# A body of the step loop cut at another place, and two norms made one

## The diff under test

A body now begins with the fourth sum of its step, instead of the route of the step before and the third sum. It goes on with the second half of the GNN, the norms, the first and second sum of the next step, the first half of that step's GNN, a part of the third sum, and the route of its own step at the end. The sums are all cut into parts between the tiles; the slots are gone and each engine has a plain list. GpSimd's moments for tiles and sends are three batches apart, counted from the third window, instead of two, and their cap lies one window later. Its wait for the last add of a step stands behind the batch's gathers instead of ahead of them. The table of tiles has two halves, for a body and the next. The preparation of the weights is spread over three bodies of six pieces instead of two of eight.

The two norms in a row (of the residual stream's sum `y`, and of that result again) become one: `t = (y - mean) * rstd(y)` and its second norm are computed as one apply of `y`, the root being seeded with `v * (1 + EPS) + EPS * EPS` of the variance `v` of `y`, instead of `v + EPS`.

```diff
-SLOTS = 32
+PIECES = 6
-APART = 2
-PARTS = ((12, 2), (15, 2), (18, 2), (21, 3), (24, 4), (28, None))
+APART = 3
+OPEN = 3
-def rsqrt_seed(dve, chain, y, var, tmp):
+def rsqrt_seed(dve, chain, y, var, tmp, scale=1.0, shift=EPS):
-    dve.tensor_scalar(ve, var, EPS, None, ALU.add).then_inc(chain, 1)
+    dve.tensor_scalar(ve, var, scale, shift, ALU.mult, ALU.add).then_inc(chain, 1)
...
-                dve.tensor_copy(cap[:, 0:STEPS - 1], upto[:, 1:STEPS, 0])
+                dve.tensor_copy(cap[:, 0:STEPS - 1], upto[:, 1:STEPS, 1])
...
GpSimd, at each batch:
-                        with pool.If(pool.snap(last_out) > 0):
-                            tile_added()
...
                         gather_batch(g)
+                        with pool.If(pool.snap(last_out) > 0):
+                            tile_added()
...
TensorE:
+            def body(b, s):
+                tiles = not prepares(b)
+                if tiles:
+                    pe.wait_ge(tab_pe, 1)
+                    pe.sem_inc(tab_pe, -1)
+                sum_part(4 * b + 3, 1, 4, True, False)
+                sum_part(4 * b + 3, 1, None, False, True)
+                if tiles:
+                    turn_tile(0)
                 turn_z(1, mB, mB_free)
                 gnn1(1, mB, mB_free)
+                if tiles:
+                    expert_in(0, s)
                 gnn2(1, mB, mB_free)
+                if tiles:
+                    turn_tile(1)
+                    expert_out(0)
+                    expert_in(1, s)
+                sum_part(4 * b + 4, 0, 1, True, False)
+                if tiles:
+                    turn_tile(2)
+                sum_part(4 * b + 4, 0, 4, False, False)
+                if tiles:
+                    expert_out(1)
+                    expert_in(2, s)
+                sum_part(4 * b + 4, 0, None, False, True)
...
+                sum_part(4 * b + 5, 1, None, False, True)
+                if tiles:
+                    turn_tile(4)
+                    expert_out(3)
+                turn_z(0, mB, mB_free)
+                if tiles:
+                    expert_in(4, s)
+                gnn1(0, mB, mB_free)
+                if tiles:
+                    turn_tile(5)
+                    expert_out(4)
+                    expert_in(5, s)
+                gnn2(0, mB, mB_free)
+                sum_part(4 * b + 6, 0, 1, True, False)
+                if tiles:
+                    turn_tile(6)
+                    expert_out(5)
                 turn_x(0, mA, mA_free)
                 turn_x(1, mB, mB_free)
+                if tiles:
+                    expert_in(6, s)
+                route()
+                sum_part(4 * b + 6, 0, 1, False, False)
+                if tiles:
+                    turn_tile(7)
+                    expert_out(6)
+                rank_rows()
+                if tiles:
+                    expert_in(7, s)
+                    pe.sem_inc(tab_free, 1)
+                sum_part(4 * b + 6, 0, None, False, True)
+                if tiles:
+                    expert_out(7)
...
ScalarE:
                 apply(t, r, applied)
-                apply(t, y, applied)
                 store_y(b)
-                apply(rows, t, scaled)
+                apply(rows, y, scaled)
...
VectorE:
                 moments(y)
-                deviations_1()
-                deviations_2()
-                second_moments()
-                deviations_1()
+                deviations_1(1.0 + EPS, EPS * EPS)
                 deviations_2()
```

More of the change, by code:

```diff
@@ L594, in steps @@
             first_step()
+            body(0, 1)
             body(1, 0)
@@ L702, in _ @@
                         gather_batch(g)
+                        with pool.If(pool.snap(last_out) > 0):
+                            tile_added()
+                            pool.reg_mov(last_out, 0)
+                            pool.nop()
             with pool.If(pool.snap(last_out) > 0):
@@ L833, in turn_z @@
             def turn_z(p, bank, free):
-                pe.wait_ge(z_ready, 1 if p == 0 else 2)
-                pe.sem_inc(z_ready, -(1 if p == 0 else 2))
+                pe.wait_ge(z_ready, 2)
+                pe.sem_inc(z_ready, -2)
                 pe.wait_ge(free, 1)
@@ L944, in expert_out @@
                 ins.then_inc(f2_ready, 1)
[L946 to L955, removed]
             def first_step():
@@ new lines, in body @@
+                if tiles:
[3 more added lines that the diff above has]
+                if tiles:
+                    turn_tile(3)
+                sum_part(4 * b + 5, 1, 1, True, False)
+                if tiles:
+                    expert_out(2)
+                    expert_in(3, s)
+                sum_part(4 * b + 5, 1, 4, False, False)
+                sum_part(4 * b + 5, 1, None, False, True)
+                if tiles:
+                    turn_tile(4)
+                    expert_out(3)
@@ L977, in first_step @@
                 turn_x(1, mB, mB_free)
-            def body(b, s):
+                if tiles:
[6 more added lines that the diff above has]
+                rank_rows()
+                if tiles:
+                    expert_in(7, s)
+                    pe.sem_inc(tab_free, 1)
+                sum_part(4 * b + 6, 0, None, False, True)
@@ L1017, in body, with more_tiles @@
-                if isinstance(b, int) and b == FFN_FROM - 1:
                     pe.wait_ge(weights_ready, 1)
                     pe.sem_inc(weights_ready, -1)
-            def more_tiles(count, beside):
+            def more_tiles(count, s, beside):
                 pe.wait_ge(tab_pe, 1)
@@ L1025, in more_tiles @@
                 for m in range(count):
-                    expert_in(m)
+                    expert_in(m, s)
                     beside()
@@ L1036, in last_body @@
                 k = WINDOWS - 1
[L1037 to L1058, removed]
+                sum_part(k, 1, OPEN, True, False)
+                more_tiles(NT, 1, lambda: sum_part(k, 1, 1, False, False))
+                more_tiles(FLUSH, 0, lambda: sum_part(k, 1, 1, False, False))
                 sum_part(k, 1, None, False, True)
@@ L1068, in tail @@
                 pe.sem_inc(batch_used, G)
-                route()
-                rank_rows()
-                more_tiles(TAIL, lambda: None)
+                more_tiles(TAIL, 1, lambda: None)
             steps(pe, first_step, body, tail)
@@ L1145, in rows_are_sent, with load_tile @@
             def rows_are_sent(steps_so_far):
-                act.wait_ge(sent, steps_so_far * (16 * 2 * WPS))
-            def load_tile(m):
-                act.reg_load(at_row, tab[0:1, 0, m:m + 1])
+                if not (isinstance(steps_so_far, int) and steps_so_far == 0):
+                    act.wait_ge(sent, steps_so_far * (16 * 2 * WPS))
+            def load_tile(m, s):
+                act.reg_load(at_row, tab[0:1, s, 0, m:m + 1])
                 at = act.snap(at_row, min_val=0, max_val=XS_ROWS - P)
@@ L1183, in scale_out @@
                 act.sem_inc(ys_ready, 1)
[L1185 to L1202, removed]
             def store_y(b):
@@ L1227, in prepare @@
             def prepare(b, n):
[L1228 to L1232, removed]
+                m = b * PIECES + n
+                if m == 0:
+                    act.wait_ge(stage_free, 1)
+                    act.sem_inc(stage_free, -1)
+                if m < NPIECES:
                     weight_load(m)
[L1234 to L1237, removed]
+                if 0 < m <= NPIECES:
+                    weight_hi(m - 1)
+                if m == NPIECES:
                     act.wait_ge(stage_free, 2)
@@ L1253, in first_step, with body @@
                 norm_x(0, 0, 1)
-                copy_zT(mA, mA_free)
-                relu_a(0, mA, mA_free)
+                copy_zT(mB, mB_free)
+                relu_a(0, mB, mB_free)
+            def body(b, s):
+                tiles, prep = not prepares(b), prepares(b)
+                if tiles:
+                    act.wait_ge(tab_act, 1)
+                    act.sem_inc(tab_act, -1)
+                    load_tile(0, s)
+                    load_tile(1, s)
+                    high_tile(0)
+                if prep:
+                    prepare(b, 0)
+                act.wait_ge(xw_free, 1)
+                act.sem_inc(xw_free, -1)
+                load_x(b + 1, s)
@@ L1256, in first_step @@
                 copy_zT(mB, mB_free)
                 relu_a(1, mB, mB_free)
-                norm_x(1, 1, 0)
+                if tiles:
+                    gelu(0, s)
+                    load_tile(2, s)
+                    high_tile(1)
+                norm_x(b + 1, s, 0)
+                if tiles:
+                    scale_out(0)
+                if prep:
+                    prepare(b, 1)
                 y_is_free()
+                if tiles:
+                    gelu(1, s)
+                    load_tile(3, s)
+                    high_tile(2)
@@ L1260, in first_step @@
                 apply(t, r, applied)
-                apply(t, y, applied)
```

(250 more changed lines are left out.)

123 lines of the change are left out of this document (19 added, 104 removed).

## What the kernel has to compute

```python
def gnn(h, edge_index):                       # h = layernorm(x)
    agg = segment_sum(h[src], dst)
    z = (1.0 + eps) * h + agg
    z = relu(z @ W1 + b1) @ W2 + b2
    return relu(layernorm(z + h) * gamma + beta)

def ffn(x):                                   # x = layernorm(x), 8 experts, the best two of each row
    xn = layernorm(x) * gamma + beta
    top_vals, top_idx = top_k(xn @ Wr + br, 2)
    w = softmax(top_vals)
    return sum(w[e] * (gelu(xn @ W1[e] + b1[e]) @ W2[e] + b2[e]) for e in top_idx)

x = x + gnn(layernorm(x), edge_index)
x = x + ffn(layernorm(x))
```

## Baseline

| | before |
|---|---|
| device time, median of 3 runs (lowest to highest) | 3410.24 us (3402.22 to 3416.93) |
| the profiled execution: its time, its span | 3409.51 us, 3407.2 us |
| TensorE matmul busy | 1976.7 us (58%) |
| VectorE busy | 1484.5 us (44%) |
| ScalarE busy | 1000.8 us (29%) |
| GpSimd busy | 2180.3 us (64%) |
| gathers into the ring (L631): count, mean | 1568, 998 ns |
| GpSimd waiting for the places of the rows (L653, before L637), whole span | 320.4 us, 25 times |
| GpSimd waiting for a finished tile (L646, before L647), whole span | 148.2 us, 43 times |
| one apply of a norm to 128x256 (L1136, t from y), median | 589 ns |
| statistics of 128x256 (L1446, of t), median | 409 ns |

### One profiled run, no edit

The page is one execution under the profiler, slowest core; times in us unless marked ns, Lnnn a source line. Parts: engine busy times, 40 slices in busy tenths (PEclk is TensorE's granted clock), DMA queues, the critical chain, the costliest instruction groups (busy, mean ns, idle before and its releaser), DMA issues. The chain is left out here.

```text
span 3407.2 us, 69778 instructions
## 1 busy us (share of the span) xinstructions
PE 1976.7 (58%) x12257; PEld 1253.5 (37%) x12258; DVE 1484.5 (44%) x4657; ACT 1000.8 (29%) x2493; POOL 2180.3 (64%) x2013
## 2 busy tenths in 40 slices
PE   0144366666666676666665666565556364468726
PEld 0022244444444444434443444343333141245414
DVE  6745555454455544454444544442515142122231
ACT  5312233333333332333322332231212030024213
POOL 3465436655566765667667777777777777777622
PEclk9976688888878887888887888786868585579858
DMA  7534324433344443444444444444444343445422
GB/s 242 178 117 127 112 72 99 100 82 95 96 102 99 109 100 91 104 107 116 101 101 112 116 108 114 115 114 110 124 99 124 96 116 108 115 117 115 84 57 33
DMA packets 275740, 368.42 MB, mean 108 GB/s; under 512 B 99227, under 2 KB 215835, under 8 KB 275103
## 3 DMA queue, kind: packets, MB, share of 16 engines
q0 software_dynamic: 115824, 261.68, 30.6%
q10 hardware_dynamic: 71134, 66.90, 6.8%
q1 hardware_dynamic: 88144, 33.36, 3.8%
HBM read 273.96 MB, written 87.82 MB: 106 GB/s over the span
## 5 line engine op out<-in xcount | busy, mean ns | idle before, releaser
L631 POOL DMA_INDIRECT ring<-normed_rows,idx_now x1568 | 1565.1, 998 | 547.1 <-issue 430.0
L798 PE MATMUL psum<-ring,onehot 128*128 x1968 | 658.2, 479 | 827.2 <-PEq L794 804.0
L798 PEld LDWEIGHTS psum<-ring,onehot 128*128 x1968 | 214.2, 109 | 1214.3 <-issue 1124.6
L925 PE MATMUL psum<-xhi,w1hi 128*128 128x128 f16 x1720 | 416.5, 251 | 177.1 <-PEq L919 174.3
L647 POOL DMA_INDIRECT out<-ys,node x215 | 359.6, 1673 | 220.6 <-POOLq L646 148.2
L1164 ACT ACTIVATE g<-psum,fb1s 128x128 f32<-128x128 f32 x860 | 245.2, 368 | 831.8 <-ACTq L1162 827.1
L637 POOL DMA_INDIRECT routed_rows<-rows,pos x200 | 202.1, 1011 | 373.7 <-POOLq L653 320.4
L925 PE MATMUL psum<-xlo,w1hi 128*128 128x128 f16 x1720 | 409.0, 247 | 0.0
L925 PE MATMUL psum<-xhi,w1lo 128*128 128x128 f16 x1720 | 406.6, 245 | 1.2
L1378 DVE TENSOR_TENSOR onehot<-iota_k,dst_f 128x512 f32 x492 | 341.2, 695 | 140.8 <-DVEq L1375 132.2
L1621 DVE TENSOR_TENSOR hid_lo<-g,hid_hi 128x512 f16<-128x512 f32 x215 | 149.3, 694 | 425.9 <-DVEq L1620 418.1
(11 more groups left out here) (204 smaller groups left out, 2689.8 us busy)
## 6 DMA issues: line engine op xcount, KB each, us to landing
tile_in<-routed_rows ACTq DMA_DIRECT2D x215, 136.0 KB, 2.3
ring<-normed_rows,idx_now POOLq DMA_INDIRECT x1568
xin<-in_x SPq DMA_DIRECT2D x10, 1280.0 KB, 8.7
normed_rows<-pair SPq DMA_DIRECT2D x10, 1280.0 KB
xw<-in_x ACTq DMA_DIRECT2D x25, 512.0 KB, 3.9
out<-y ACTq DMA_DIRECT2D x25, 512.0 KB
ys<-in_ffn_W ACTq DMA_DIRECT2D x16, 512.0 KB, 3.9
idx_now<-in_src_cols SPq DMA_DIRECT2D x398, 2.0 KB
```

The lines of the kernel that those rows point to most:

```text
L631: pool.indirect_dma_start(ring[:, (g * U + j) * 2 * D:(g * U + j + 1) * 2 * D], None, table, bass.IndirectOffsetOnAxis(ap=idx_now[:, g, j: ...
L798: ins = pe.matmul(agg(bank), onehot[:, bass.ds(at + j * P, P)], ring[:, bass.ds(row + j * 2 * D, 2 * D)], start=start and j == 0, stop=False)
L925: ins = pe.matmul(f1(m)[:, c * P:(c + 1) * P], w[:, bass.ds(here, P)], v[:, k * P:(k + 1) * P], start=(n == 0), stop=(n == 3 * KD - 1))
```

## Timing with the edit

Change in run time: -6.3%.

The kernel after took 3196.76 us (median of 4 runs, 3193.2 to 3199.0) against 3412.51 us of the kernel before beside it (median of 4, 3402.22 to 3416.93). The ratio is 0.9371, 95% interval 0.9347 to 0.9394. The profiled execution has a span of 3197.3 us, 209.9 us less than that of before.

What follows compares the result with a forecast made beforehand. GpSimd was taken to set the pace, held up by waits for places and, from 1800 us, filled by gathers. Savings of 120, 30, 10 and 8 us made 168 us, or 3242 us, stated as 3250 us; range 3120 to 3390 us.

Steps and rivals of the forecast that it cites:

- one ring: 600 to 1800 us: GpSimd waits 184.3 us for places until TensorE's third window and route finish; TensorE waits 217.2 us for ungathered batches.
- two thirds of the 184.3 us of place waits: 600 to 1800 us: about 120 us of GpSimd's waits for places would go.
- the tiles' own chain: 600 to 1800 us: the limit a faster step meets, given as why only about 120 us of 184.3 us would go.
- 30 us for the place waits: Outside 600 to 1800 and 1800 to 3000 us: about 30 us of the other 111.6 us of place waits would go.
- 8 us more for the last step: Last step: one norm less would save about 8 us.
- 10 us for the half from 1800 us on that gathers fill: 1800 to 3000 us, where gathers keep GpSimd busy: little gain, 10 us.
- the norm leaves the way from sums to places: Second norm, four applies of 0.59 us, four statistics of 0.41 us and small operations, no longer stands between sums and places.
- the route inside the third sum: Route stands inside the third sum instead of behind it, tile work between its links, loosening the wait; no size of its own.
- the fourth sum and the finer parts only move: They take no GpSimd work away, so the gather-bound half gains little; no size of their own.
- The way to the other side: Eight-batch ring fills, GpSimd waits for free slots, freed place waits become finished-tile waits: 3440 us; slower given 0.13.

## Review

### Why the prediction was right, and where its sum was off

**Main cause.** GpSimd, which sets the pace of this kernel, waited 320.4 us for the places of the routed rows; after the change it waits 106.0 us, 214.4 us less, where the span lost 209.9 us. Its waits for indices and slots fell by 27.1 us besides, and 31.8 us came back as other waits, gaps and slightly longer work. The largest part comes from making the two norms one: alone, in the kernel before, it took the time from 3415.5 to 3292.9 us; with the second norm put back, the kernel after took 3326.8 us instead of 3196.8 us. The rest is the later asking and the new cut of the body:

| one norm | asked one batch later | new cut of the body | us |
|---|---|---|---|
| no | no | no | 3412.5 to 3416.3 |
| yes | no | no | 3292.9 |
| no | yes | no | 3351.9 |
| yes | yes | no | 3248.1 |
| no | yes | yes | 3326.8 |
| yes | no | yes | 3244.4 |
| yes | yes | yes | 3196.8 |

Taken off singly from the whole, the norm is worth 130.0 us, the new cut 51.3 us and the later asking 47.7 us. "New cut" stands for all else of the change: the body's new begin and end, the sums in parts, the later cap of GpSimd's moments and its later wait for the last add, and the weights prepared over three bodies.

**That GpSimd's place waits and TensorE's waits for its sums are one ring, and the change loosens it: right.** From 600 to 1800 us the place waits fell from 184.3 to 15.1 us, TensorE's waits before the edge sums from 217.2 to 147.6 us. Both halves show in one step of the kernel before: GpSimd waited 15.74 us for places, and then TensorE 5.49 us for the first batch gathered behind that wait. But TensorE's longest wait in that step, 7.08 us, was for VectorE's one-hots; the forecast spoke only of batches that had not been gathered. All parts act on GpSimd's queue: gathers, sends and adds to the output are all issued there, and each stands behind the waits of the one ahead. The Trainium skill ("DMA: Bandwidth & Descriptors", section "SWDGE vs HWDGE vs iDMA") states that a DMA that accumulates must come from GpSimd; in this case's trace the adds, sends and gathers do stand in its one list, and the 1568 gathers alone keep it busy for 1570.0 us of 3197.3.

**That two thirds of the 184.3 us of place waits from 600 to 1800 us would go, since a faster step meets the tiles' own chain: the term was too small.** Over the same twelve of the 25 steps, from the 4th to the 16th step's sends, 165.8 us of place waits went and the kernel won 150.8 us, not 120 us. The limit named was real, but the new cut moves it: with the one norm and the later asking and the old cut, GpSimd's waits for finished tiles rose from 148.2 to 192.7 us; with the new cut they stayed at 148.0 us.

**The other terms.** The sum has 30 us for the place waits before 600 us and behind 3000 us, 8 us more for the last step, and 10 us for the half from 1800 us on that gathers fill. Up to the 4th step's sends the kernel won 38.1 us, but only 13.4 us of place waits went there; 40.1 us of waits for indices and slots did, a kind that the prediction has only as one that might grow. That the 30 us came near is luck. Behind the 24th step's sends 13.9 us were won, 10.7 us of them in place waits. Between the 16th and the 24th step, where gathers set the pace, 24.5 us of place waits went, but only 7.1 us were won, so the 10 us were about right. Together the kernel won 209.9 us between the profiled executions instead of 168 us; 30.8 us of the difference lie between the sends of the 4th and the 16th step.

**That the norm leaves the way from sums to places: right, but it got no term of its own save 8 us in the last step.** This was the wrong weight: the text told of the later asking and the route's new place first, and the runs give the norm the most. The second norm sat in VectorE's list ahead of the one-hots of the next sum. In one step of the kernel before, TensorE stood idle for 7.08 us until VectorE had finished norm and affine operations; with the one norm alone, the same sum of the same step started after 0.31 us, and GpSimd's place wait in that step was 7.51 us instead of 15.74 us.

**That the route inside the third sum loosens the ring: right in sign, small.** With the route put back behind the whole third sum the kernel after took 3214.4 us, 17.6 us more.

**That the fourth sum and the finer parts only move, and so got no term: not so for the new cut as a whole.** With the one norm and the later asking in both, the new cut took the kernel from 3248.1 to 3196.8 us (ratios to the kernel before of 0.9504 and 0.9371, intervals apart). Between the 4th and the 16th step's sends it won 45.0 us, with waits for finished tiles down from 76.6 to 34.1 us and place waits from 49.0 to 18.5 us. That the half which gathers fill gains little is right: 7.1 us for the whole change.

**The way to the other side: it did not come, but half of it is real.** The forecast was that freed place waits turn into waits for finished tiles and free slots. With the later asking alone in the kernel before, that is what happened to 73.9 of 136.4 us (47.3 us of waits for tiles and 26.6 us for slots). Over the span of the whole change neither wait grew.

What stays open: which of the pieces of the new cut lets the tiles finish sooner. Only the place of the third sum was tried by itself. Nor did any run tell apart what TensorE's higher granted clock (a mean of 0.80 of full speed over the span before, 0.82 after) gave back.

### What to carry to other kernels

A chain of small operations that takes little of an engine's time can still set the pace if what another engine waits for stands behind it in an in-order list: look for the first operation behind the chain and for who was idle until it started. When a wait is moved by asking later, add up all the waits of that queue, not the one that shrank, since part of it can come back as the next wait. Compare the same steps of two kernels and not the same stretch of time, which holds more work in the faster one. And when a change has several parts, give each its own term in the sum before adding.

### What the runs showed of the hardware

Small VectorE operations in a dependent chain cost mainly the step from one to the next. In the second norm of the kernel before, on 128x4 elements:

```profile
1070.82 0.17 DVE L61 TENSOR_SCALAR small<-small 128x4 f32<-128x4 f32 x1
1070.90 0.16 DVE L62 TENSOR_SCALAR small<-small 128x4 int32<-128x4 int32 x1
1071.21 0.17 DVE L65 TENSOR_SCALAR small<-small 128x4 int32<-128x4 int32 x1
1071.53 0.16 DVE L73 TENSOR_TENSOR small<-small 128x4 f32<-128x4 f32 x1
```

The second operation (L62) follows the first (L61) without a wait and starts 0.08 us behind it. The third and the fourth each wait for the one ahead and start 0.31 and 0.32 us behind it, at about 0.16 us of work each. The Trainium skill ("VectorE: DVE Perf Modes", section "The TRN2 errata — SBUF-src ops pay a fixed extra latency per instruction") gives a measured fixed term of about 150 cycles at 0.96 GHz, which is 0.16 us as an estimate from that page; the rows agree with it. Its section "The DRAIN you can't avoid" states of eight copies that a semaphore after each cost nothing extra; here operations with a wait between them started 0.31 us apart instead of 0.08 us, and for so small ones the measurement decides.

TensorE's granted clock rose with its work: from 600 to 1200 us it was busy for 401.74 us at a mean of 0.84 of full speed before, and for 454.76 us at 0.90 after, a mean over its two levels of 1.2 and 2.4 GHz.
